# Half of the Q and K strips loaded half a block later, and the load of the softmax sums moved one step

### What does this kernel compute?

```python
xn = layernorm(x)
q = heads(xn @ Wq + bq); k = heads((xn @ Wk + bk) @ Wl + bl); v = heads((xn @ Wv + bv) @ Wl + bl)
attn = softmax(q @ k.T / sqrt(8))              # 16 heads, 256 x 256 each, 32 sequences
a = merge_heads(attn @ v) @ Wo + bo
gate = softmax(top2((xn @ gate_w + gate_b) / 0.9))
h = gelu(xn @ w1[e] + b1[e])                   # 128 -> 512, for the 2 chosen experts e
out = layernorm(sum_e gate[e] * (h @ w2[e] + b2[e])) * ln_g + ln_b
y = x + a + out
```

### What does the change do?

For every block but the first, the strip loads are split. ScalarE still issues eight loads in the max half, of planes 0 and 1 alone. Planes 2 and 3 are loaded by eight DMAs of SyncE at the start of the softmax half, after the last tile's store and loads. TensorE waits for them before the first unit that uses an upper plane, and the store of a later block's Q waits until they have landed. Apart from that, SyncE issues the loads of the sums and denominators in step 2 of the max half, where it was step 1.

```diff
--- before.py
+++ after.py
@@ -129,6 +129,11 @@
 
     early = [] if b == 0 else [n for at in early_units(b).values() for n in at]
     return early + [n for n in range(UNITS) if n not in early]
+
+
+def first_upper(b):
+
+    return next(n for n in max_order(b) if n >= UNITS // 2)
 
 
 def build(nc, x, wq, bq, wk, bk, wv, bv, wl, wlp, bl, blp, wo, bo, gate_w, gate_b, w1, b1t, w2, b2t,
@@ -261,7 +266,7 @@
         q_ps_ready, k_ps_ready, v_ps_ready = sem("q_ps_ready"), sem("k_ps_ready"), sem("v_ps_ready")
         q_split, k_split, v_ready = sem("q_split"), sem("k_split"), sem("v_ready")
         strips_set, ones_stored = sem("strips_set"), sem("ones_stored")
-        q_stored, k_stored, qk_loaded = sem("q_stored"), sem("k_stored"), sem("qk_loaded")
+        q_stored, k_stored, qk_loaded, upper_loaded = sem("q_stored"), sem("k_stored"), sem("qk_loaded"), sem("upper_loaded")
         max_scored, soft_scored, max_done = sem("max_scored"), sem("soft_scored"), sem("max_done")
         mT_ps_ready, mT_ready = sem("mT_ps_ready"), sem("mT_ready")
         m_stored = [sem("m_stored0"), sem("m_stored1")]
@@ -338,6 +343,8 @@
                 sp.wait_ge(q_split, 2 * b + 2)
                 if b > 0:
                     sp.wait_ge(qk_loaded, STRIPS * b)
+                if b > 1:
+                    sp.wait_ge(upper_loaded, STRIPS * (b - 1))
                 store_hl(q_dram, q_hl, (0, 0, 1), q_stored)
 
             def store_k(b):
@@ -350,6 +357,16 @@
                 for j in range(4):
                     for strips, src in ((Qs, q_dram), (Ks, k_dram)):
                         sp.dma_start(strips[32 * j:32 * j + 24, 0, :, :].bitcast(F32), src[j]).then_inc(qk_loaded, 16)
+
+            def load_upper(b):
+                sp.wait_ge(q_stored, 48 * b + 48)
+                sp.wait_ge(k_stored, 48 * b + 48)
+                if b >= 2:
+                    sp.wait_ge(soft_scored, UNITS * (b - 1))
+                for j in range(4):
+                    for strips, src in ((Qs, q_dram), (Ks, k_dram)):
+                        sp.dma_start(strips[32 * j:32 * j + 24, b % 2, PL // 2:PL, :].bitcast(F32), src[j][:, PL // 2:PL]
+                                     ).then_inc(upper_loaded, 16)
 
             def store_m(b, side):
                 sp.wait_ge(mT_ready, 2 * b + side + 1)
@@ -411,7 +428,7 @@
                             store_m(b, side)
                     if i <= len(qs) - 1:
                         after_tile(qs[i - 1])
-                    if i == 1:
+                    if i == 2:
                         load_num(b - 1)
                     if i == MT_STEPS[0] + 1:
                         load_m(b, 0)
@@ -427,6 +444,8 @@
                 qs = tiles_of(b)
                 if len(qs):
                     after_tile(qs[-1])
+                if b + 1 < NB:
+                    load_upper(b + 1)
                 if b >= LAST:
                     store_r(b - 1)
                     load_r(b - 1)
@@ -640,7 +659,7 @@
                     if b >= 2:
                         act.wait_ge(soft_scored, UNITS * (b - 1))
                 for strips, src in ((Qs, q_dram), (Ks, k_dram)):
-                    act.dma_start(strips[32 * j:32 * j + 24, b % 2, :, :].bitcast(F32), src[j]).then_inc(qk_loaded, 16)
+                    act.dma_start(strips[32 * j:32 * j + 24, b % 2, 0:PL // 2, :].bitcast(F32), src[j][:, 0:PL // 2]).then_inc(qk_loaded, 16)
 
             def ln1_apply(b):
                 act.wait_ge(nmr_ready, b + 1)
@@ -1311,6 +1330,8 @@
                 g, j, s = unit(n)
                 if n == max_order(b)[0]:
                     pe.wait_ge(qk_loaded, STRIPS * (b + 1))
+                if b > 0 and n == first_upper(b):
+                    pe.wait_ge(upper_loaded, STRIPS * b)
                 for u in range(2):
                     for d in range(2):
                         rows = slice(32 * (j + d), 32 * (j + d) + 24)
```

### What does the profiler show before the change?

One profiled execution on the slowest core, in us unless ns is written; L12 is line 12 of the kernel. 1 busy time (PEld: TensorE's weight loads), 2 busy tenths in 40 slices (PEclk: granted clock), 3 DMA queues, 4 the chain that ended last, 5 costly groups with the idle time before them and its releaser, 6 DMA issues.

```text
span 961.2 us, 19762 instructions
## 1 busy us (share of the span) xinstructions
PE 820.3 (85%) x7149; PEld 589.2 (61%) x7149; DVE 633.6 (66%) x1254; ACT 483.9 (50%) x779; POOL 363.7 (38%) x368
## 2 busy tenths in 40 slices
PE   4468799887999889999999999999989998776775
PEld 4455486755867567585767768585866757433333
DVE  7675546676467745666666566656758879766773
ACT  4305456555564645646465665646555563323333
POOL 3471100037266200775405010105445176742433
PEclk9557898999899899999999999999999999655557
DMA  8875583765646548585765738386765857153212
GB/s 271 258 218 186 162 224 120 236 201 163 178 149 175 135 122 207 160 249 174 181 170 160 203 108 234 108 200 195 177 163 151 232 152 197 44 143 59 63 46 64
DMA packets 109822, 159.49 MB, mean 166 GB/s; under 512 B 20016, under 2 KB 60592, under 8 KB 109728
## 3 DMA queue, kind: packets, MB, share of 16 engines
q1 hardware_dynamic: 79328, 105.11, 38.4%
q10 hardware_dynamic: 22208, 36.33, 14.6%
q0 software_dynamic: 8192, 16.79, 6.2%
HBM read 94.87 MB, written 65.36 MB: 167 GB/s over the span
## 4 chain that ended last, share of the span: by engine, by line
PE 58%; DVE 25%; issue 9%; ACT 2%; DMA 2%; ACTq 2%; SPq 1%; POOL 0%; DVEq 0%; POOLq 0%
PE ab_ps L1398 15%; PE c_ps L1385 14%; PE ab_ps L1352 9%; DVE mx L958 8%; PE s_ps L1339 4%; PE s_ps L1317 3%; DVE o_sb L980 3%; PE ab_ps L1199 2%; PE c_ps L1317 2%; PE ab_ps L1201 2%; PE ab_ps L1306 2%; ACTq L739 2%; PE ab_ps L1362 2%; PE ab_ps L1200 2%; DVE ysb L972 1%
## 5 line engine op out<-in xcount | busy, mean ns | idle before, releaser
L685 ACT ACTIVATE prob<-s_ps 128x1024 f32<-128x1024 f32 x256 | 253.4, 1024 | 190.9 <-PE s_ps L1339 190.9
L958 DVE TENSOR_REDUCE mx<-s_ps 128x4 f32<-128x1024 f32 x146 | 171.3, 1216 | 56.2 <-PE s_ps L1317 56.1
L678 ACT ACTIVATE h<-c_ps,w_buf 128x256 f32<-128x256 f32 x340 | 136.5, 471 | 138.9 <-PE c_ps L1385 138.7
L1398 PE MATMUL ab_ps<-w_all,h 128*128 x1360 | 177.9, 287 | 9.3 <-DVE mT L966 6.3
L1385 PE MATMUL c_ps<-xgT,w_buf 128*128 128x256 f32 x680 | 167.5, 390 | 15.9 <-ACT xgT L669 9.4
L1398 PEld LDWEIGHTS ab_ps<-w_all,h 128*128 128x128 f32 x1360 | 166.9, 200 | 16.1 <-issue 15.2
L1352 PE MATMUL ab_ps<-prob,V 128*16 128x256 f32 x2048 | 152.0, 419 | 3.1
L1385 PEld LDWEIGHTS c_ps<-xgT,w_buf 128*128 128x128 f32 x680 | 124.9, 194 | 37.0 <-ACT xgT L669 12.6
L958 DVE TENSOR_REDUCE mx<-c_ps 128x4 f32<-128x1024 f32 x110 | 134.3, 1221 | 17.3 <-PE c_ps L1317 16.7
L522 POOL DMA_INDIRECT xs_dram<-xn,dest x128 | 123.7, 967 | 47.0 <-issue 37.3
L550 POOL TENSOR_TENSOR num<-num,rden 128x512 f32<-128x512 f32 x15 | 19.1, 1274 | 323.5 <-DMA rden<-r_dram 289.7
(11 more groups left out here) (166 smaller groups left out, 854.3 us busy)
## 6 DMA issues: line engine op xcount, KB each, us to landing
w_buf<-wrec SPq DMA_DIRECT2D x85, 322.0 KB
q_dram<-q_hl SPq DMA_DIRECT2D x48, 256.0 KB
k_dram<-k_hl SPq DMA_DIRECT2D x48, 256.0 KB
Qs<-q_dram ACTq DMA_DIRECT2D x60, 192.0 KB
Ks<-k_dram ACTq DMA_DIRECT2D x60, 192.0 KB
xg<-xs_dram SPq DMA_DIRECT2D x85, 128.0 KB, 5.1
y_dram<-ysb SPq DMA_DIRECT2D x85, 128.0 KB
xs_dram<-yg ACTq DMA_DIRECT2D x10, 512.0 KB, 5.2
```

Source lines behind the costliest of these rows:

```text
L678: nc.scalar.activation(h[:, q % 2, c, :], c_ps[:, c // 2, c % 2 * TS:(c % 2 + 1) * TS], ACT.Gelu, bias=w_buf[:, q % WB, B1 + c:B1 + c + 1] ...
L685: nc.scalar.activation(prob[:, n % PSLOTS], s_ps[:, n % 2], ACT.Exp, scale=SCALE).then_inc(exp_done, 1)
L958: nc.vector.tensor_reduce(mx[:, 2 * s:2 * s + 2, 4 * g + j:4 * g + j + 2].rearrange("p u j -> p j u"), banks.rearrange("p j (u k) -> p j u ...
L1398: last = nc.tensor.matmul(b_ps[:, u * P:(u + 1) * P], h[:, q % 2, c, u * P:(u + 1) * P], w2_all[:, bass.ds(expert, 1), c, :].rearrange("p ...
```

### How fast was the old version?

| | |
|---|---|
| median of 3 runs | 965.72 us (960.98 to 970.56) |
| the profiled execution | 962.97 us, span of the core 961.2 us |
| TensorE matmul busy | 820.3 us, 85% of the span |
| VectorE busy | 633.6 us, 66% |
| ScalarE busy | 483.9 us, 50% |
| GpSimd busy | 363.7 us, 38% |
| SyncE's DMA queue (q1) | 105.11 MB, 38.4% of 16 engines |
| ScalarE's DMA queue (q10) | 36.33 MB, 14.6% |
| chain that ended last | PE 58%, DVE 25%, issue 9%, DMA 2% |

### Faster or slower?

The kernel now needs 2.6% more time.

The changed kernel took 993.01 us (989.99 to 995.66, 4 runs) against 965.99 us (960.98 to 970.56) before. The ratio is 1.0257, 95% interval [1.0196, 1.0317]. The profiled execution took 993.46 us, with a span of 991.7 us.

The account below looks back on a forecast made before the run. TensorE was taken as the bound, with almost no gap in the max half. Stalls of 4 + 22.5 = 26.5 us, less about 2 for lighter traffic, gave 24 us more: 990 us, 8 in 10 between 970 and 1004.

Parts of the forecast that it names:

- That the loads, and not the strips, make the loss: Max half: later strips end no TensorE wait; the denominators' load, 5.9 us from issue to use, has no room for delay.
- That VectorE's order carries the wait to TensorE: Max half: the eviction of the expert's output stands behind the reciprocal, 0.47 us after its start, then the down product.
- When the denominators land: Max half: issued at about 416.55 us, 5.0 us to land instead of 5.9, so there at about 421.5.
- the new down product starts ... 2.5 us late: Max half: down product at 422.4 us instead of 419.90; 2.5 us in each of nine blocks, 22.5 us.
- Nothing behind it has idle time to give back: After the late down product in a max half: no later idle time makes up the 2.5 us.
- The blocks I took as cheap: Blocks 1 to 4: VectorE also does layer norm and routing and is later itself, so 1 us each, 4 us.

### Why the kernel became slower, and where the prediction was right and wrong

**The main cause.** The loads of the denominators moved from step 1 to step 2 of each max half, and the reciprocal in step 3 wasn't moved with them. VectorE waited for them 25.1 us in 10 waits, where it had waited 0.9 us in 3. Moving these loads alone on the kernel before gives a ratio of 1.0245 [1.0184, 1.0305], as large as the whole change's 1.0257 [1.0196, 1.0317]; with only the denominators' load back in step 1 the changed kernel has 0.9926 [0.9887, 0.9965], and with the reciprocal moved a step later 0.9906 [0.9859, 0.9954]. This is shown. The forecast was 990 us; it measured 993.01, against 965.99 before. That the two lie so close is in part luck: the forecast held idle time of TensorE alone and sized it at about twice what it was, and left out that matmuls also ran longer at a lower granted clock. The two misses nearly cancel.

**That the loads, and not the strips, make the loss: right.** I had said that TensorE waited for strips only once, in block 0, and that loading half of them later ends no such wait. With the strips split and the loads back in step 1 the kernel took 970.03 us beside 973.73 on the same chip, 0.9978 [0.9935, 1.002].

**That VectorE's order carries the wait to TensorE: right.** The prediction named the bias addition behind the reciprocal and the down product behind that. TensorE's waits at the down product for that addition rose from 1.3 to 13.3 us. The Trainium skill, "PSUM — Partial Sum Buffer", "Engine vs sequencer instructions", says that VectorE's queue is strictly first in, first out; by that rule an instruction behind a waiting one can't pass it, and the trace agrees: the addition starts 0.46 or 0.47 us after the start of the reciprocal, whether that had waited 3.31 us or not at all.

**When the denominators land: 0.7 us too late in the estimate.** I took 5.0 us from issue to use. In the ten stalled max halves it was 3.5 to 5.0 us, on average 4.3 (issue starts against reciprocal starts, for example 484.87 and 489.88, 602.20 and 605.73). With the strips split and the loads late the tiles' rows landed in a median of 3.1 us instead of 5.1. But the split strips are at most a small part of the shorter way of the denominators: with the loads late and the strips whole, it was 2.7 to 6.5 us in the eleven stalled max halves, on average 4.6. What else made it shorter than 5.9 us wasn't tested. The Trainium skill, "DMA: Bandwidth & Descriptors", "Latency and other measured facts", says that lighter load on the memory makes a DMA's fixed cost smaller; the two medians of the rows agree with that, though they don't tell memory from queue.

**The step that failed: "the new down product starts ... 2.5 us late", nine times.** The idle time of TensorE before the down products behind the ten stalled reciprocals was 0.31 to 1.97 us, 1.2 us on average, and the waits for the bias addition rose by 12.0 us in all, not by 26.5. In nine of the ten 1.3 us of VectorE's stall was hidden under what TensorE had in hand (3.31 us of stall left 1.97, 1.65 left 0.31; in the tenth 1.0 was hidden). The forecast had it later mainly for two reasons: the 0.7 us of the landing, and SyncE's issue, which in the changed kernel came about 0.5 us after the start of step 2's down product (484.87 against 484.39 us; nine of the ten lie within 0.3 to 0.7) where I had counted 0.9 (416.55 against 415.68 for the same product before). The term was sized at about twice what it measured.

**What filled the gap in its place: a term I hadn't in the sum, the lower granted clock.** Eight blocks, from the reciprocal of block 5 to that of block 13 (blocks counted from 0), compared over their windows; columns are length, busy us and instructions of PE, PEld, DVE, ACT and POOL, granted clock, DMA share and GB/s. First the kernel before:

```profile
363.20:801.20 438.00, 412.40 (x3811) 305.30 (x3810) 293.19 (x515) 254.88 (x416) 168.06 (x166) 1.00 0.66 179
```

The changed kernel:

```profile
377.10:832.40 455.30, 420.43 (x3794) 309.83 (x3793) 295.69 (x513) 253.56 (x413) 174.73 (x171) 0.97 0.62 172
```

The kernel with the strips split and the loads left in step 1:

```profile
366.50:799.50 433.00, 409.99 (x3820) 304.71 (x3818) 296.89 (x515) 256.49 (x420) 174.82 (x171) 1.00 0.64 182
```

The changed kernel needs 22.3 us more than the last one (455.3 - 433.0). TensorE is idle for 11.9 us of that (34.9 against 23.0) and busy for 10.4 more with nearly the same work (3794 and 3820 matmuls, busy for 420.4 and 410.0 us). So in these blocks about half of the loss is waiting and half is matmuls that run longer. The same holds against the kernel before: of 17.3 us, 9.3 are idle time and 8.0 longer matmuls. Over the whole span the longer matmuls are the larger part: the changed kernel took 30.5 us more than the kernel before (991.7 against 961.2), of which 8.6 are idle time of TensorE and 21.9 busy time (842.2 against 820.3). These are single profiles, and the one with the loads back in step 1 is the fastest of its ten runs, made where the kernel before took 973.73 us and not 965.99, so the shares are rough. The granted clock in these blocks was 0.97 in the changed kernel and 0.98 in the one with the late loads alone, and 1.00, rounded, in the four profiles without such stalls, the kernel before among them. Directly behind the stall that left TensorE idle for 1.97 us it was 0.54 over 3.5 us, and then full again. The Trainium skill, "TensorE: Matmul & The Clock Gate", "Part 1: The HAM clock gate", says that the array is clocked at 1.2 GHz when idle and at 2.4 GHz when busy; that fall agrees with it. The next stretch doesn't fit that division: from 515 to 525 us, in a softmax half, TensorE was busy for 9.64 of the 10 us and the granted clock was 0.68. So the falls directly behind a stall are only a part of the 10.4 us. In these eight blocks the changed kernel has five falls to half, some 24 us in all, of which two, some 7 us, lie directly behind a stall. Such a fall also happens without any stall, in a softmax half of the kernel before:

```profile
716.00:719.50 3.50, 3.50 (x23) 1.82 (x27) 1.53 (x3) 1.97 (x2) 2.75 (x3) 0.56 0.21 56
```

The kernel before, the one with only the denominators early and the one with the later reciprocal have one fall of 3 to 4 us each in their eight blocks, and the one with both loads back in step 1 has none. The one with the loads alone late has four. So falls were more frequent in the two kernels with stalls; that the stalls bring the ones that don't follow them directly wasn't tested by itself.

**"Nothing behind it has idle time to give back": not quite.** The kernel before had 5.4 us of waits of the up product in 7 cases that the profile gives no releaser; the late loads alone left 3.8 us, and the three kernels with split strips and without stalls at most 0.4 us. So with the strips split these waits are all but gone. Whether that shows in the time is open: of the three kernels without stalls, two are measurably faster than before (0.9926 and 0.9906) and the one that changes the strips alone isn't (0.9978, interval to 1.002). A gain of the split by itself of up to 0.7% isn't excluded.

**The blocks I took as cheap.** I had given blocks 1 to 4 one microsecond each, VectorE being late itself there. The reciprocal waited 3.0 us in block 2 and 1.7 in block 4, and not at all in blocks 1 and 3, which have the layer norms; nor did it in block 13. So there were ten stalls, not thirteen, and some in blocks that I had taken as cheap. These blocks also lost more than the 4 us they were given. From the reciprocal of block 1 to that of block 5, first the kernel before, then the changed one:

```profile
128.50:363.20 234.70, 208.87 (x1875) 155.42 (x1875) 149.37 (x274) 129.89 (x216) 76.18 (x76) 0.94 0.60 169
128.10:377.10 249.00, 219.41 (x1890) 160.84 (x1889) 152.79 (x275) 131.25 (x220) 76.41 (x76) 0.91 0.55 163
```

Of the 14.3 us more, 3.8 are idle time of TensorE and 10.5 longer busy time, a little of which is that 15 more matmuls fall into the stretch. With the loads back in step 1 the stretch took 238.0 us, and with the loads alone late 240.4. The granted clock is under 1.00 here even without stalls (0.94 before), so how much of this the stalls made is open.

### What carries over to other kernels?

When a load is moved later, look at the instruction that consumes it and at how long before its use it had landed, not at the size of the load: 32 KB whose wait had been 0.9 us in all cost 2.5% when issued one step, some 4 us, later. On an engine that works in order the price is paid by whatever stands behind the consumer, so move the consumer by the same step, or put it behind the work that others wait for. When sizing a stall of a TensorE that is otherwise busy, take off what it still has in hand, and look at the granted clock behind it, since half or more of this loss was matmuls that ran longer.

### What did the hardware show that I hadn't expected?

TensorE's granted clock fell to half after pauses of only 1.97 and 2.79 us, and the down product behind each took 3.58 us (16 matmuls) and 3.48 us (15 in the trace) instead of 1.95. It fell behind three of the ten stalls of the changed kernel, those that left TensorE idle for 1.69, 1.86 and 1.97 us. After a pause of 1.41 us in another block it didn't fall, and the product took 2.05 us:

```profile
432.50:435.40 2.90, 1.92 (x17) 1.92 (x18) 2.81 (x12) 0.00 (x0) 2.40 (x3) 1.00 0.73 228
```

But the length of the pause doesn't decide it alone. With the loads alone late, the clock stayed full behind a pause of 2.31 us, and was 0.54 over the 3.7 us behind one of 1.73 us:

```profile
310.90:313.20 2.30, 2.30 (x20) 2.30 (x20) 2.12 (x7) 1.28 (x1) 0.00 (x0) 1.00 0.88 188
712.10:715.80 3.70, 3.69 (x17) 3.70 (x18) 3.62 (x16) 0.00 (x0) 0.00 (x0) 0.54 0.84 195
```

Nor did it fall only behind such pauses: in a softmax half of the changed kernel it was 0.68 over ten microseconds in which TensorE was busy for 9.64:

```profile
515.00:525.00 10.00, 9.64 (x86) 4.49 (x85) 5.81 (x7) 5.63 (x7) 0.00 (x0) 0.68 0.23 82
```

The DMA issue of a strip mostly kept ScalarE's queue busy for 0.77 us with four planes and for 0.30 to 0.39 us with two.
